# Softplus sum moved to TensorE and ScalarE, five readouts on GpSimd, chunks written out, in a two-layer Mamba and expert kernel

### What is the reference?

```python
u = jax.nn.silu(u)                       # after the causal convolution
dt, Bm, Cm = jnp.split(x_dbl, [DT_RANK, DT_RANK + D_STATE], axis=-1)
dt = jax.nn.softplus(jnp.einsum('blr,dr->bld', dt, dt_proj_w) + dt_proj_b)
A = -jnp.exp(A_log)
def step(h, inputs):
    dt_t, B_t, C_t, u_t = inputs
    dA = jnp.exp(dt_t[:, :, None] * A)                          # the decay
    h = dA * h + (dt_t * u_t)[:, :, None] * B_t[:, None, :]     # the scan
    y = jnp.einsum('bdn,bn->bd', h, C_t)                        # the readout and its sum
    return (h, y)
```

### What does the change do?

Softplus is ln(1 + e^-|x|) + relu(x) less the rounding rest `rr`. Before, VectorE made it with two operations; now TensorE adds the three parts with an identity and a negated identity into PSUM (`prep_add`, behind the sums of a chunk), and ScalarE copies the sum out to `dd` (`prep_dd`, behind decay 1 of the next chunk). GpSimd reads out items 1, 4, 7, 10, 13 instead of 0, 3, 6, 8, 11, 13, and VectorE eleven instead of ten; neighbouring items of VectorE are read out after both scans and, where their rows of C are neighbours too, in one instruction (items 2 and 3, 5 and 6, 8 and 9, 14 and 15). The five chunks of an image are written out on VectorE instead of looped. The gate stands behind scan 2 instead of scan 0, the rest `rr` is made behind scan 13 instead of at the end.

```diff
-ON_POOL = (0, 3, 6, 8, 11, 13)
+ON_POOL = (1, 4, 7, 10, 13)
...
-SUM_ORDER = tuple(sorted(range(ITEMS), key=lambda i: i if i in ON_DVE else min(i + 2.5, ITEMS - 1.5)))
-HCP = 3
-HCD = 5
-AT_SILU, AT_EXP, AT_ONE, AT_LN, AT_BC, AT_DT, AT_DTU, AT_Y = 6, 10, 11, 15, 13, 5, 3, 0
+LAST_OF = tuple(i + 1 if FIRST[i] else i for i in range(ITEMS))
+SUM_ORDER = tuple(sorted(range(ITEMS), key=lambda i: LAST_OF[i] + 2 if i in ON_DVE else i + 3.1))
+HCP = 5
+HC_SLOT = (0, 1, 2, 3, 4, 5, 6, 1, 2, 3, 4)
+HC_GAP = tuple(min(d for d in range(1, ND + 1) if HC_SLOT[n - d] == HC_SLOT[n]) for n in range(ND))
+HCD = max(HC_SLOT) + 1
+AT_SILU, AT_EXP, AT_ONE, AT_LN, AT_BC, AT_DT, AT_DTU, AT_Y, AT_RR, AT_DD = 6, 10, 11, 15, 13, 3, 4, 2, 13, 1
...
             def prep_z(k):
+                pe.wait_ge(front_act, START + ACTS * k)
                 nc.tensor.matmul(front[:, 1, 0:TC], m["wz"][:, :], xs[:, 2:2 + TC],
...
+            def prep_add(k):
+                pe.wait_ge(front_act, START + ACTS * k + A_LN)
+                nc.tensor.matmul(front[:, 1, 0:TC], g["ident"][:, :], ab[:, :], start=True, stop=False)
+                nc.tensor.matmul(front[:, 1, 0:TC], g["ident"][:, :], rx[:, :], start=False, stop=False)
+                pe.wait_ge(front_dve, START + DVES * k + D_R)
+                nc.tensor.matmul(front[:, 1, 0:TC], nident[:, :], rr[:, :], start=False, stop=True).then_inc(front_mm, 1)
...
                     if at == AT_DT + 1:
                         prep_bc(k + 2)
+                prep_add(k + 2)
...
-                nc.scalar.activation(front[:, 1, 0:TC], ex[:, :], ACT.Ln, bias=1.0).then_inc(front_act, 1)
+                nc.scalar.activation(ab[:, :], ex[:, :], ACT.Ln, bias=1.0).then_inc(front_act, 1)
+
+            def prep_dd(k):
+                act.wait_ge(front_mm, START + MMS * k + MM_ADD)
+                if not (isinstance(k, int) and k == 0):
+                    act.wait_ge(dt_stored, 16 * NG * k)
+                nc.scalar.activation(dd[:, 0, :], front[:, 1, 0:TC], ACT.Copy).then_inc(front_act, 1)
...
-                        elif FIRST[free]:
-                            act.wait_ge(carry_done, START + COPIES[-1] * k + COPIES[free] - COPIES[-1] * before)
                         else:
-                            act.wait_ge(hc_ready, START + ND * k + ON_DVE.index(free) + 1 - ND * before)
+                            act.wait_ge(hc_ready, START + ND * k + ON_DVE.index(LAST_OF[free]) + 1 - ND * before)
                         nc.scalar.activation(state[:, STATE_BANK[i], 0:TC], rep[:, par * REP_ROWS + i // NM, :], ACT.Exp,
                                              scale=m["acol"][:, i:i + 1]).then_inc(decay_ready, 1)
+                        if i == AT_DD:
+                            prep_dd(k + 1)
...
-                pool.wait_ge(front_dve, START + DVES * k + D_DT)
+                pool.wait_ge(front_act, START + ACTS * k + A_DD)
...
-            def prep_dt(k):
-                done = START + DVES * k
-                dve.wait_ge(front_act, START + ACTS * k + A_LN)
-                dve.wait_ge(front_dve, done + D_R)
-                nc.vector.tensor_tensor(front[:, 1, 0:TC], front[:, 1, 0:TC], rr[:, :], ALU.subtract).then_inc(front_dve, 1)
-                if not (isinstance(k, int) and k == 0):
-                    dve.wait_ge(dt_stored, 16 * NG * k)
-                dve.wait_ge(front_dve, done + D_LR)
-                nc.vector.tensor_tensor(dd[:, 0, :], front[:, 1, 0:TC], rx[:, :], ALU.add).then_inc(front_dve, 1)
...
-                with dve.Fori(0, CPB) as c:
+                for c in range(CPB):
...
                     def read_out(i):
-                        n = ON_DVE.index(i)
-                        dve.wait_ge(scan_done, START + ITEMS * k + i + 1)
-                        if not FIRST[i] and not SECOND[i]:
-                            nc.vector.tensor_copy(carry[:, i:i + 1], state[:, STATE_BANK[i], TC - 1:TC]).then_inc(carry_done, 1)
-                        dve.wait_ge(hc_summed, START + ND * k + n + 1 - HCD)
-                        nc.vector.tensor_tensor(hc[:, n % HCD, :], state[:, STATE_BANK[i], 0:TC],
-                                                rep[:, bass.ds(c_rows + 3 * NG + i % NM, 1), :],
-                                                ALU.mult).then_inc(hc_ready, 1)
-                        if FIRST[i]:
-                            dve.wait_ge(scan_done, START + ITEMS * k + i + 2)
-                            nc.vector.tensor_copy(carry[:, i:i + 2], state[:, STATE_BANK[i]:STATE_BANK[i] + 2, TC - 1]).then_inc(carry_done, 1)
+                        end = LAST_OF[i] + 1
+                        n, width, bank = ON_DVE.index(i), end - i, STATE_BANK[i]
+                        dve.wait_ge(scan_done, START + ITEMS * k + end)
+                        nc.vector.tensor_copy(carry[:, i:end], state[:, bank:bank + width, TC - 1]).then_inc(carry_done, 1)
+                        dve.wait_ge(hc_summed, START + ND * k + n + width - HC_GAP[n + width - 1])
+                        at_once = width if i % NM + width <= NM else 1
+                        for w in range(0, width, at_once):
+                            nc.vector.tensor_tensor(hc[:, HC_SLOT[n + w]:HC_SLOT[n + w] + at_once, :],
+                                                    state[:, bank + w:bank + w + at_once, 0:TC],
+                                                    rep[:, bass.ds(c_rows + (i + w) % NM, at_once), :], ALU.mult).then_inc(hc_ready, at_once)
...
                         if i == AT_Y:
                             gate(k)
-                        if i - 1 in ON_DVE:
-                            read_out(i - 1)
-                    read_out(ITEMS - 1)
-                    prep_rr(k + 2)
-                    prep_dt(k + 2)
+                        if i == AT_RR:
+                            prep_rr(k + 2)
+                        if i - 1 in ON_DVE and not FIRST[i - 1]:
+                            read_out(i - 2 if SECOND[i - 1] else i - 1)
+                    read_out(ITEMS - 2 if SECOND[ITEMS - 1] else ITEMS - 1)
```

More of the change, by code:

```diff
@@ L245, in phase_mamba @@
         u, sz = sb("u", [P, UBUFS, TC]), sb("sz", [P, UBUFS, TC])
+        nident = sb("nident", [P, P])
         ab, ex, rx, rr = sb("ab", [P, TC]), sb("ex", [P, TC]), sb("rx", [P, TC]), sb("rr", [P, TC])
@@ L267, in phase_mamba @@
         ysum, front = ps("ysum", [P, BANK]), ps("front", [P, 2, BANK])
-        xs_loaded, rep_loaded, bc_stored, dt_stored = sem("xs_loaded"), sem("rep_loaded"), sem("bc_stored"), sem("dt_stored")
+        xs_loaded, rep_loaded, bc_stored, dt_stored, minus_ready = sem("xs_loaded"), sem("rep_loaded"), sem("bc_stored"), sem("dt_stored"), sem("minus_ready")
         front_mm, front_act, front_dve, front_pool = sem("front_mm"), sem("front_act"), sem("front_dve"), sem("front_pool")
@@ L277, in phase_mamba @@
         half_ready, vare_ready, rstd_ready = sem("half_ready"), sem("vare_ready"), sem("rstd_ready")
-        MM_U, MM_Z, MM_DT, MM_BC, MMS = 1, 2, 3, 4, 4
-        A_U, A_Z, A_ABS, A_RELU, A_EXP, A_ONE, A_BC, A_LN, ACTS = 1, 2, 3, 4, 5, 6, 7, 8, 8
-        D_R, D_LR, D_DT, DVES = 1, 2, 3, 3
+        MM_U, MM_Z, MM_DT, MM_BC, MM_ADD, MMS = 1, 2, 3, 4, 5, 5
+        A_U, A_Z, A_ABS, A_RELU, A_EXP, A_ONE, A_BC, A_LN, A_DD, ACTS = 1, 2, 3, 4, 5, 6, 7, 8, 9, 9
+        D_R, DVES = 1, 1
         REPS = 2 * NS
@@ L468, in _ @@
                 if s == AT_U1:
+                    pe.wait_ge(minus_ready, 1)
+                    prep_add(0)
                     prep_u(1)
@@ L475, in _ @@
                 tiles["tensor_weights"](pe, 1)
+            prep_add(1)
             with pe.Fori(0, NCH) as k:
@@ L491, in _ @@
                         pe.wait_ge(hc_ready, START + ND * k + n + 1)
-                        nc.tensor.matmul(ysum[:, 0:TC], sel[:, i // NM, :], hc[:, n % HCD, :],
+                        nc.tensor.matmul(ysum[:, 0:TC], sel[:, i // NM, :], hc[:, HC_SLOT[n], :],
                                          start=False, stop=end).then_inc(hc_summed, 1)
@@ L583, in _ @@
                 if s == AT_U1:
+                    prep_dd(0)
                     prep_silu(1)
@@ L732, in _ @@
                 first, end = k * GT, (k + 1) * GT
+                if k == 1:
+                    nc.vector.tensor_scalar(nident[:, :], g["ident"][:, :], -1.0, None, ALU.mult).then_inc(minus_ready, 1)
                 for t in range(first, end):
@@ L744, in _ @@
                     prep_rr(0)
-                    prep_dt(0)
                 if k >= 1:
@@ L751, in _ @@
             prep_rr(1)
-            prep_dt(1)
             if l == 0:
@@ L777, in _ @@
                     dve.wait_ge(rep_loaded, 16 * REPS * (k + 1))
-                    c_rows = dve.snap(k % 2 * REP_ROWS)
+                    c_rows = dve.snap(k % 2 * REP_ROWS + 3 * NG)
                     def read_out(i):
-                        n = ON_DVE.index(i)
-                        dve.wait_ge(scan_done, START + ITEMS * k + i + 1)
-                        if not FIRST[i] and not SECOND[i]:
```

(10 more changed lines are left out.)

### What did one profiled run look like?

The page is one execution under the profiler, slowest core; times in us unless marked ns, Lnnn a source line. Parts: engine busy times, 40 slices in busy tenths (PEclk is TensorE's granted clock), DMA queues, the critical chain, the costliest instruction groups (busy, mean ns, idle before and its releaser), DMA issues. The chain is left out here.

```text
span 2048.6 us, 28304 instructions
## 1 busy us (share of the span) xinstructions
PE 1561.3 (76%) x6076; PEld 916.6 (45%) x6077; DVE 1282.9 (63%) x2380; ACT 987.9 (48%) x1594; POOL 1188.4 (58%) x1147
## 2 busy tenths in 40 slices
PE   5678777777778648998883477777777777379996
PEld 3222222222258637998773222222222226346664
DVE  5799999999984201111112599999999997301112
ACT  4677777777752101221111677777777773111112
POOL 3699999999951430222222299999999992321110
PEclk9799999999986769999996699999999996589997
DMA  5777777777773212786764677777777775323333
GB/s 155 186 171 173 173 173 173 174 178 178 176 216 116 60 55 69 209 234 188 200 194 106 153 175 173 178 178 178 173 176 173 172 173 171 109 68 107 104 112 103
DMA packets 108960, 319.37 MB, mean 156 GB/s; under 512 B 19645, under 2 KB 76173, under 8 KB 98061
## 3 DMA queue, kind: packets, MB, share of 16 engines
q1 hardware_dynamic: 97080, 302.37, 58.5%
q0 software_dynamic: 11840, 16.54, 3.8%
HBM read 256.65 MB, written 62.18 MB: 156 GB/s over the span
## 5 line engine op out<-in xcount | busy, mean ns | idle before, releaser
L684 POOL TENSOR_TENSOR mamba_dbu<-mamba_rep 128x462 f32<-128x462 f32 x640 | 677.3, 1086 | 46.5 <-DMA mamba_rep<-dt_rows 40.8
L492 PE MATMUL mamba_ysum<-mamba_hc,all_sel 128*128 128x462 f32 x800 | 423.7, 613 | 235.8 <-DVE mamba_hc L786 235.1
L606 ACT ACTIVATE mamba_state<-mamba_rep,all_m_acol 128x462 f32<-128x462 f32 x640 | 388.8, 638 | 242.3 <-DVE mamba_last L801 241.4
L804 DVE TENSOR_TENSOR_SCAN mamba_state<-mamba_state,mamba_carry,mamba_dbu 128x462 f32<-128x462 f32 x400 | 453.8, 1170 | 7.3 <-ACT mamba_state L606 7.3
L492 PEld LDWEIGHTS mamba_ysum<-mamba_hc,all_sel 128*128 128x128 f32 x800 | 127.4, 194 | 518.2 <-DVE mamba_hc L786 500.7
L679 POOL TENSOR_TENSOR mamba_hcp<-mamba_last,mamba_rep 128x462 f32<-128x462 f32 x240 | 267.0, 1113 | 44.0 <-DVE mamba_last L801 36.5
L801 DVE TENSOR_TENSOR_SCAN mamba_last<-mamba_state,mamba_last,mamba_dbu 128x462 f32<-128x462 f32 x240 | 279.3, 1164 | 14.7 <-POOL mamba_dbu L684 8.8
L786 DVE TENSOR_TENSOR mamba_hc<-mamba_state,mamba_rep 128x462 f32<-128x462 f32 x400 | 246.8, 619 | 0.0
L487 PE MATMUL mamba_ysum<-mamba_hcp,all_sel 128*128 128x462 f32 x480 | 239.9, 582 | 0.0
L1140 POOL DMA_INDIRECT token_rows<-moe_eo,moe_dest x44 | 68.3, 1553 | 292.1 <-ACT moe_eo L1297 232.0
L1355 DVE TENSOR_TENSOR moe_h<-moe_sg,moe_up 128x512 f32<-128x512 f32 x62 | 42.6, 687 | 237.8 <-PE moe_up L1178 165.3
(11 more groups left out here) (209 smaller groups left out, 2195.7 us busy)
## 6 DMA issues: line engine op xcount, KB each, us to landing
mamba_rep<-bc_rows SPq DMA_DIRECT2D x168, 462.0 KB, 7.2
mamba_rep<-dt_rows SPq DMA_DIRECT2D x168, 462.0 KB, 7.4
weights_wgu<-in_L_gu_dram SPq DMA_DIRECT2D x88, 512.0 KB
dt_rows<-mamba_dd SPq DMA_DIRECT2D x168, 115.5 KB, 7.6
weights_w<-in_L_w_dram SPq DMA_DIRECT2D x16, 1024.0 KB, 8.7
slot_rows<-mamba_fill SPq DMA_DIRECT2D x24, 522.0 KB, 5.5
mamba_xs<-seq_scratch SPq DMA_DIRECT2D x92, 116.0 KB, 9.2
moe_xs<-slot_rows SPq DMA_DIRECT2D x44, 130.5 KB, 2.2
```

Source lines behind the costliest of these rows:

```text
L492: nc.tensor.matmul(ysum[:, 0:TC], sel[:, i // NM, :], hc[:, n % HCD, :], start=False, stop=end).then_inc(hc_summed, 1)
L606: nc.scalar.activation(state[:, STATE_BANK[i], 0:TC], rep[:, par * REP_ROWS + i // NM, :], ACT.Exp, scale=m["acol"][:, i:i + 1]).then_inc( ...
L684: pool.tensor_tensor(dbu[:, i % 4, :], rep[:, first + NG + i // NM, :], rep[:, first + 2 * NG + i % NM, :], ALU.mult).then_inc(dbu_ready, 1)
L804: nc.vector.tensor_tensor_scan(bank, bank, dbu[:, i % 4, :], carry[:, i:i + 1], ALU.mult, ALU.add).then_inc(scan_done, 1)
```

### What were the times without the change?

| what | value |
|---|---|
| median of 3 runs | 2055.4 us (2051.66 to 2056.65) |
| the profiled execution's own time | 2050.32 us |
| its span | 2048.6 us |
| VectorE (DVE) busy | 1282.9 us, 63% |
| TensorE (PE) busy | 1561.3 us, 76% |
| GpSimd (POOL) busy | 1188.4 us, 58% |
| ScalarE (ACT) busy | 987.9 us, 48% |
| 1340 to 1640 us, in the second layer's scan: DVE, POOL, PE, ACT | 293.0, 279.8, 232.7, 217.0 of 300 us |

### What did the forecast say?

VectorE was taken to set the time around a chunk's end; scan 2's new wait of 2.6 us less 1.3 us saved, times 40 chunks, gave about +50 us, less a little for overlapping waits: 2100 us, range 2055 to 2125.

### What happened to the run time?

New time over old: 1.0136, so slower.

| | before | after |
|---|---|---|
| median | 2054.84 us (10 runs, 2047.02 to 2058.55 and one of 5158.04) | 2080.8 us (9 runs, 2069.21 to 2088.41) |
| ratio to before, 95% interval | | 1.0136 [1.0111, 1.0162] |
| the profiled execution's own time, its span | 2050.32, 2048.6 us | 2088.69, 2086.9 us |
| two gates inside an image, distance | 26.13 us | 27.41 us |
| two gates across an image's turn, distance | 26.53 us | 27.41 us |

The gate is VectorE's product of `ysum` with `sz`, once in each chunk, so the distance of two gates is the length of a chunk. All distances here are differences of two start times of the timeline, and a mean chunk is the mean of 18 such distances in layer 0, the first left out. A ratio compares fast executions alone: those more than 1.5% above the fastest of the same kernel count as slow and stand outside it.

What follows compares the result with a forecast made beforehand.

Steps and rivals of the forecast that it cites:

- counts as the same: Whole kernel: the forecast's case of a time neither faster nor slower, chance 0.08, beside faster 0.18 and slower 0.74.
- The wait: Scan 2 on VectorE, in every chunk: waits 2.6 us for decay 2, which ScalarE runs after the copy of dd.
- a route of 5.6 us: From the last readout's end through TensorE's two sums and three additions, ScalarE's copy and decay 2, with handovers: 5.6 us.
- 3.0 us of VectorE's work: VectorE before scan 2: only scans 0 and 1 (1.18 us each) and one readout (0.63 us) fill the route.
- VectorE's work, forecast as 25.2 us: VectorE per chunk: softplus, most idle time and readout overlaps saved, one readout added; net about 1.3 us less, 25.2 us.
- the base: Chunk length before the change, from scan 0 at 306.29 us to scan 0 at 332.82 us: 26.5 us.
- forecast +50 us: Both layers' scans: 2.6 us of wait less 1.3 us saved, over 40 chunks, about +50 us.
- The chunks written out on VectorE: VectorE at a chunk's start: most of the 0.32 us of idle time, taken for the loop's turn, is saved.
- The DMA: Store of dd comes later and eats slack of the DMA, expected not to bind at the longer chunk of 27.8 us.
- The other side: TensorE reaches the additions early, scan 2 does not wait, chunk 25.2 or about 26 us: 2003 to 2035 us; faster, 0.18.
- an estimated 0.08 us: VectorE's merged readouts: four small overlaps a chunk, each saving an estimated 0.08 us, from 0.63 us against 0.54 us.

### Why was the prediction right, and where its sizes were off?

The prediction was a slower kernel, 2100 us, because scan 2, VectorE's third scan of a chunk, would wait in each chunk for its decay; measured were 2080.8 us, 1.0136 [1.0111, 1.0162] of the kernel before. The direction and the mechanism came as forecast. The time grew by 26 us and not by the 45 us of the forecast, and at a threshold of 2% it counts as the same, a case to which the forecast gave a chance of 0.08.

The main cause is the one forecast. ScalarE's copy of `dd` stands between decays 1 and 2. It can begin only 4.3 us after VectorE's last readout of the chunk before has ended, because TensorE has two sums and the three additions to do first. ScalarE works in order and stands at the copy for up to 5.12 us, so decay 2 is late: scan 2 begins 5.44 us after that readout's end, and VectorE has other work for only 2.75 us of this time. Scan 2 waits the remaining 2.69 us in each ordinary chunk, and a chunk (the distance of two gates) grows from 26.13 to 27.41 us. With the copy moved behind decay 4 and all else left, scan 2 waits for nothing, the chunk falls to 26.6 us on average, and the kernel takes 1.0061 [1.0018, 1.0104] of the time before. With the three additions moved ahead of the last two sums instead, scan 2 does not wait either, the chunk falls to 25.8 us and the kernel to 0.9949 [0.991, 0.9988]. With a quarter of the replicated bytes left out and all else as changed, the chunk stays at 27.41 us, so late rows are not the cause.

- **The wait, forecast as 2.6 us:** 2.69 us. The forecast set a route of 5.6 us (five matmuls 4.25, the copy 0.6, decay 2 another 0.6, handovers 0.15) against 3.0 us of VectorE's work; the trace has 5.44 us against 2.75 us. The five matmuls end 4.15 us after they began, and the copy takes 0.56 us.
- **VectorE's work, forecast as 25.2 us (a chunk of 26.5 us less 1.3 us saved):** 24.72 us (27.41 less 2.69). The step that failed is the base: the 26.5 us were read from a chunk that crosses an image's turn, and the chunks inside an image take 26.13 us. So the chunk was forecast as 27.8 us instead of 27.41. The base cancels in the difference of the two kernels: forecast as 1.3 us a chunk, it is 1.28 us inside an image and 0.88 us across a turn, and so the sum of the scan stages comes close: forecast +50 us, in the profiles 2 x 23.7 = +47.4 us.
- **The chunks written out on VectorE, forecast as some 0.3 us won in each:** true inside an image and wrong in all. Done alone in the kernel before, it shortens the ordinary chunk by 0.4 us, adds some 6 us to the chunk across a turn, and makes the mean chunk of layer 0 0.67 us longer. In the changed kernel the cost of the turn (2.5 us, of which 1.90 us are idle time that nothing in the records ends) is hidden: it falls into the wait of scan 2, which drops there from 2.69 to 0.19 us.
- **The DMA, forecast not to bind in the longer chunk:** right, by the run with a quarter of the replicated bytes left out. The same bytes left out where the additions come earlier take the mean chunk from 25.8 to 25.2 us: there, with scan 2's wait gone, the DMA matters.
- **The other side, forecast as 2003 to 2035 us if TensorE reached the additions early and scan 2 did not wait:** too low. With the additions moved earlier the kernel takes 2041.84 us. Its chunks across a turn take 27.1 to 27.5 us, some 2.5 us more than its shortest, and scan 0 waits up to 1.94 us because the replicated rows come too late for 24.6 us chunks.
- **From +47 to +26 us:** the medians differ by 26 us, and the profiled executions by 38 us; that of the changed kernel was the longest of its eleven. In the profiles the scan stages are 47.4 us longer and the rest of the span 9 us shorter. That rest holds the expert layers, whose program the change leaves alone; from layer 0's last gate to layer 1's first, and from layer 1's last to the end, it varies between 904 and 952 us over the eight kernels profiled. The mean granted TensorE clock does not order it: 904 us at 0.894, 952 us at 0.899, 911 us at 0.933. Twenty-five other runs of the kernel before spread from 2023.87 to 2062.33 us. What makes it vary was not tried, so why the medians keep only 26 of the 47 us is open.

### What carries over to other kernels?

Moving an operation off the busiest engine can lose what it saves when its new place in another engine's program is ahead of something the busy engine will want: here ScalarE, working in order, turned its wait for a late sum into a wait of 2.69 us on VectorE, against 1.41 us saved there. Before taking an operation, count from the last input to the first use on the new route (here 5.44 us) against the work the busy engine has left in that time (2.75 us); then put the producer ahead of work that can wait, or the consumer behind work that cannot. A cost hidden inside another wait shows only once that wait is gone, so read the length of a unit of work from several units, not from one across a boundary.

### What did the runs show of the hardware?

The turn of a loop with a long body cost VectorE far more than that of a short one. In the kernel before, whose five chunks of an image are an inner loop, an idle 0.32 us stands before a chunk's first scan inside an image, and at an image's turn the first operation follows the last by 0.05 us (332.10 to 332.15 us). With the five chunks written out, and nothing else changed, VectorE stands idle 6.27 us at an image's turn. In the changed kernel with softplus back on VectorE it is 4.79 us in the same place of layer 0 and 3.2 to 3.4 us in layer 1, and in the changed kernel itself about 2 us; the records name no releaser. The packets of the instruction queue rise at the same time; the kernel before, the changed kernel, and the kernel before written out:

```profile
q14 instruction: 23, 0.18, 0.0%
```
```profile
q14 instruction: 57, 0.47, 0.1%
```
```profile
q14 instruction: 64, 0.52, 0.1%
```

The Trainium skill, Runtime: NRT & Kernel Launch, section Instruction fetch mechanics, says that instructions are fetched ahead in order, and that a taken branch to code that is not in the small window held on the engine stalls until it is fetched. The waits and the packets agree with that; that the wait is this fetch is not shown, and why it differs between 2 and 6 us is open. The same section of the Trainium skill gives this as a reason why kernels prefer full unrolling where possible. Here unrolling the inner loop alone, inside an outer one, made the mean chunk of layer 0 26.87 us instead of 26.20.

Two neighbouring readouts in one instruction are worth little: in the changed kernel the one of 924 columns begins at 314.00 us and the next scan at 315.03, 1.03 us, against twice the 0.54 us that a single readout of the kernel before takes until the next operation (303.44 to 303.98 us). That is 0.05 us for each pair, where the forecast put an estimated 0.08 us.
